# Layer 0: the skip term as the first product of TensorE's sums, and ScalarE copies the sums of passes 0 to 2 too

## The diff under test

A 128x128 diagonal matrix per channel tile, `identity * skip[:, 0, j]`, is built by VectorE at the start of layer 0 of every image, ahead of the first scan. It lies in a row of the working memory that is free then. The sums of passes 0 to 2 begin with the product of this matrix with `u[:, j]`, in the same place of TensorE's queue where the later passes have identity times `y[:, j]`. VectorE's collect is gone; ScalarE copies `YACC` to `y` after every pass.

```diff
@@ -200,6 +200,8 @@
         source0, state0 = room[:, 9:14, :], room[:, 14:22, :]
         b_ring0, c_ring0 = room[:, 29:33, :], room[:, 33:36, :]
 
+        skip_diag = flat(8, 9, J * P).rearrange("p (j m) -> p j m", j=J)
+
         delta1 = room[:, 0:3, :]
         csum = [room[:, 3:7, :], room[:, 7:11, :]]
         delta_cols = room[:, 11:13, :]
@@ -236,7 +238,7 @@
                  "b_line0", "b_line1", "b_line2", "c_line0", "c_line1",
-                 "decay", "source", "scan", "spread", "weigh", "weigh_pool", "sum",
+                 "skip_diag", "decay", "source", "scan", "spread", "weigh", "weigh_pool", "sum",
                  "dcol", "cs", "drows", "dcols", "gate", "source1", "gated", "gated_last", "ones", "scan1", "hsum", "weigh1", "sum1",
                  "yinit", "yev", "ysum", "cen", "sq", "rs", "nrm", "aff", "gat", "res"]
         S = {n: semaphore("s_" + n) for n in names}
@@ -532,16 +534,17 @@
                 i, j, n = UNITS[g]
                 if n == 0 and i * J + j > 0:
                     before = i * J + j - 1
-                    if before < J:
-                        pe.wait_ge(S["yev"], at("yev", (0, 0, before), b))
-                    else:
-                        pe.wait_ge(S["ysum"], at("ysum", (before // J, before % J), b))
+                    pe.wait_ge(S["ysum"], at("ysum", (before // J, before % J), b))
                 if g == 0 and b > 0:
                     pe.wait_ge(S["ev"], at("ev", ("out", 1, 0), b - 1))
-                if n == 0 and i > 0:
+                if n == 0 and i == 0:
+                    pe.wait_ge(S["skip_diag"], at("skip_diag", j, b))
+                if n == 0:
 
                     for h in range(2):
-                        nc.tensor.matmul(bank[:, YACC + h, :], identity[:, :], y[:, j, halves(h)],
+                        weights = skip_diag[:, j, :] if i == 0 else identity[:, :]
+                        before = u if i == 0 else y
+                        nc.tensor.matmul(bank[:, YACC + h, :], weights, before[:, j, halves(h)],
                                          start=True, stop=False)
 
             def sum_states(b, g):
@@ -554,7 +557,7 @@
                     for line in range(2):
                         part = lines_in(SCANS[i][1], h, 2, line)
                         ins = nc.tensor.matmul(dst[line][part], identity[:, :], src[line][part],
-                                               start=(i == 0 and n == 0 and line == 0), stop=(n == N - 1 and line == 1))
+                                               start=False, stop=(n == N - 1 and line == 1))
                 ins.then_inc(S["sum"], note("sum", (i, j, n)))
 
             def put_off(g):
@@ -834,7 +837,7 @@
                 for g in range(len(UNITS) + 2):
                     if g < len(UNITS):
                         i, j, n = UNITS[g]
-                        if n == 3 and i * J + j > J:
+                        if n == 3 and i * J + j > 0:
                             collect(b, i * J + j - 1)
                         decay(b, g)
                     if g == 1:
@@ -1220,12 +1223,15 @@
                 nc.vector.tensor_tensor(state, state, whole(WORK[0]), ALU.mult).then_inc(
                     S["weigh"], note("weigh", UNITS[g]))
 
-            def collect(b, j):
-                dve.wait_ge(S["sum"], at("sum", (0, j, N - 1), b))
-                nc.vector.scalar_tensor_tensor(y[:, j, :], u[:, j, :], skip[:, 0, j:j + 1], whole(YACC),
-                                               ALU.mult, ALU.add).then_inc(S["yev"], note("yev", (0, 0, j)))
+            def skips(b):
+                if b > 0:
+                    dve.wait_ge(S["ev"], at("ev", ("z", 1, J - 1, 1), b - 1))
+                for j in range(J):
+                    nc.vector.tensor_scalar(skip_diag[:, j, :], identity[:, :], skip[:, 0, j:j + 1], None,
+                                            ALU.mult).then_inc(S["skip_diag"], note("skip_diag", j))
 
             def scans0(b):
+                skips(b)
                 for g in range(len(UNITS) + 1):
                     if g < len(UNITS):
                         scan(b, g)
@@ -1235,10 +1241,6 @@
                     if g == 3 and b > 0:
                         residual(b - 1, 1, 0)
                         residual(b - 1, 1, 1)
-                    if g == len(UNITS):
-                        continue
-                    if n == 1 and 1 <= i * J + j <= J:
-                        collect(b, i * J + j - 1)
 
             def scans1(b):
                 nc.vector.memset(bank[:, HSUM, 0:1], 1.0).then_inc(S["ones"], note("ones", 0))
```

## The program it belongs to

```python
def _selective_scan(u, delta, A, Bs, Cs, D):        # one of K = 8 directions, N = 16 states
    def step(h, inp):
        ul, dl, bl, cl = inp
        dA = jnp.exp(dl[..., None] * A)
        h = dA * h + (dl * ul)[..., None] * bl[:, :, None, :]
        y = jnp.einsum('bkdn,bkn->bkd', h, cl)
        return (h, y)
    _, ys = jax.lax.scan(step, h0, (uL, dL, BL, CL))
    y = jnp.moveaxis(ys, 0, -1)
    return y + D[None, :, :, None] * u              # the skip term

# layer 0, x of (8, 32, 32, 192), DI = 384 channels, L = 1024 places
xc = silu(depthwise_conv3x3(xc) + conv_b)           # u of the kernel
...
out_y = _selective_scan(xs, delta, A, Bsx, Csx, Ds.reshape(K, DI))
...
y = y0 + y1 + y2 + y3 + y4 + y5 + y6 + y7           # each brought back to the order of xc
y = (y - mu) * rsqrt(var + 1e-05) * ln_w + ln_b     # over the channels
y = y * silu(z)
return y @ W_out.T

x = x + layer0(_gn(x))
x = x + layer1(_gn(x))                              # a similar layer, not touched
```

## The kernel as it stood

| | |
|---|---|
| time, median of 3 runs | 15642.82 us (15638.57 to 15650.55) |
| span of the profiled execution | 15638.3 us |
| granted TensorE clock, mean of the span | 0.946 |
| VectorE busy | 14604.3 us, 93% |
| GpSimd busy | 13820.4 us, 88% |
| TensorE busy | 12948.2 us, 83% |
| ScalarE busy | 8897.0 us, 57% |
| ScalarE idle ahead of its decays, ended by VectorE's scan | 3258.4 us |
| VectorE idle ahead of the first scan of the second image, ended by GpSimd | 7.90 us |

### Profiler output for the unedited kernel

How to read it: one execution, slowest core, us unless ns; L and a number is a source line. 1 busy time by engine, 2 the same in 40 slices (tenths; PEclk the granted TensorE clock), 3 DMA queues, 4 the chain that set the end, 5 groups by cost and what they waited for, 6 DMA issues and landing times.

```text
span 15638.3 us, 128313 instructions
## 1 busy us (share of the span) xinstructions
PE 12948.2 (83%) x42560; PEld 7615.4 (49%) x42560; DVE 14604.3 (93%) x8593; ACT 8897.0 (57%) x8571; POOL 13820.4 (88%) x5892
## 2 busy tenths in 40 slices
PE   7887888878888788887888878888788887888878
PEld 4553355533555335553355533555335553355533
DVE  8998989989899899998999989999899998999988
ACT  4455745457454674556744567445674456744567
POOL 7997979979799798997989978899788997889978
PEclk8999999999999999999999999999999999999999
DMA  5662256622566225662256622566225662256622
GB/s 180 211 214 104 86 180 213 211 101 86 185 212 211 100 84 187 214 210 98 82 193 212 210 95 81 193 213 213 93 78 199 213 211 92 76 200 213 211 87 77
DMA packets 696921, 2473.06 MB, mean 158 GB/s; under 512 B 79292, under 2 KB 101064, under 8 KB 696264
## 3 DMA queue, kind: packets, MB, share of 16 engines
q1 hardware_dynamic: 696264, 2464.85, 45.9%
HBM read 2448.81 MB, written 15.73 MB: 158 GB/s over the span
## 4 chain that ended last, share of the span: by engine, by line
POOL 47%; issue 18%; DVE 13%; PE 11%; DMA 7%; ACT 3%; DVEq 0%; POOLq 0%; SPq 0%; ACTq 0%
POOL room L1043 24%; POOL room L1086 7%; DMA room<-bc_rows 7%; POOL room L1052 5%; POOL room L1078 4%; POOL room L1089 4%; DVE room L1279 4%; DVE room L1212 3%; PE bank L621 3%; POOL room L1033 3%; DVE room L1220 3%; PE bank L556 2%; PE bank L407 2%; DVE u L1169 1%; DVE room L1299 1%
## 5 line engine op out<-in xcount | busy, mean ns | idle before, releaser
L1043 POOL TENSOR_TENSOR room<-room 128x1024 f32<-128x1024 f32 x3072 | 7161.8, 2369 | 0.6
L1212 DVE TENSOR_TENSOR_SCAN room<-bank,room 128x1024 f32<-128x1024 f32 x3072 | 6936.5, 2278 | 75.7 <-POOL room L1043 71.7
L556 PE MATMUL bank<-room,identity 128*128 128x256 f32 x24576 | 5985.2, 389 | 188.5 <-DVE room L1220 188.5
L556 PEld LDWEIGHTS bank<-room,identity 128*128 128x128 f32 x24576 | 4758.9, 195 | 1333.5 <-DVE room L1220 269.6
L825 ACT ACTIVATE bank<-room,a 128x1024 f32<-128x1024 f32 x3072 | 3411.3, 1115 | 3273.9 <-DVE room L1212 3258.4
L621 PE MATMUL bank<-room,identity 128*128 128x512 f32 x6144 | 3011.5, 641 | 860.8 <-DVE room L1299 728.4
L1279 DVE TENSOR_TENSOR_SCAN room<-bank,room 128x1024 f32<-128x1024 f32 x1536 | 3431.5, 2274 | 54.1 <-POOL room L1086 33.6
L1220 DVE TENSOR_TENSOR room<-room,bank 128x1024 f32<-128x1024 f32 x2304 | 2764.1, 1200 | 387.3 <-PE bank L526 374.1
L621 PEld LDWEIGHTS bank<-room,identity 128*128 128x128 f32 x6144 | 1204.8, 204 | 2667.3 <-issue 1257.2
L1086 POOL TENSOR_TENSOR room<-room 128x1024 f32<-128x1024 f32 x768 | 2224.3, 2919 | 56.2 <-ACT room L908 26.7
L1052 POOL TENSOR_TENSOR room<-room 128x1024 f32<-128x1024 f32 x768 | 1817.1, 2366 | 344.1 <-DVE room L1212 343.0
(11 more groups left out here) (115 smaller groups left out, 8767.1 us busy)
## 6 DMA issues: line engine op xcount, KB each, us to landing
room<-bc_rows SPq DMA_DIRECT2D x4608, 512.0 KB, 4.4
wx<-in_w_x SPq DMA_DIRECT2D x65, 162.0 KB
bc_rows<-xdbl SPq DMA_DIRECT2D x72, 128.0 KB, 5.3
pictures<-in_x SPq DMA_DIRECT2D x8, 768.0 KB, 10.9
out_x<-pictures SPq DMA_DIRECT2D x8, 768.0 KB, 7.2
win<-in_w_in SPq DMA_DIRECT2D x16, 288.0 KB, 6.1
room<-in_w_in SPq DMA_DIRECT2D x16, 288.0 KB, 5.0
room<-in_w_out SPq DMA_DIRECT2D x16, 288.0 KB, 5.6
```

What stands on the lines that cost most here:

```text
L556: ins = nc.tensor.matmul(dst[line][part], identity[:, :], src[line][part], start=(i == 0 and n == 0 and line == 0), stop=(n == N - 1 and l ...
L1043: nc.gpsimd.tensor_tensor(source0[:, g % SOURCES, :], du0[:, j, :], b_ring0[:, g % BROWS, :], ALU.mult).then_inc(S["source"], note("source ...
L1212: nc.vector.tensor_tensor_scan(run(state0[:, g % STATES, :]), run(whole(DECAY0[g % 2])), run(source0[:, g % SOURCES, :]), 0.0, ALU.mult, A ...
```

## On the chip

New time over old: 0.9955, so close to no change.

The kernel with the change takes 15575.11 us (median of 4 runs, 15560.53 to 15583.04), against 15645.6 us for the kernel before (4 runs): a ratio of 0.9955, with a 95% interval of 0.9942 to 0.9968.

A forecast was written before the change was run, and what follows sets the result against it. VectorE, 93% busy, was taken to bound the kernel where the change acts. From 15642.8 us, 30.6 us of collects came off and about 2 us for TensorE was added: 15614 us, range 15597 to 15637 us.

The forecast's parts named there:

- VectorE loses 24 collects of 1.275 us, and all of it comes off the path.: VectorE's queue in passes 0 to 2: collects lying between scans that nothing else delays go, saving 30.6 us.
- The diagonal matrices cost 0.2 us each and hide in the wait for the first source.: Ahead of an image's first scan: 24 small VectorE products fit its 7.90 us wait for GpSimd, counted as nothing.
- TensorE's product fits into idle time, so it costs nothing or up to 8 us.: Starts of passes 0 to 2: 1.98 us of products fit idle gaps of 3.91 and 2.83 us; about 2 us lost.
- At the start of an image the product reaches over by about 1 us, if the clock is low.: TensorE's 2.83 us gap: products take about twice 1.98 us at the lower clock; given back at most once per image.
- Passes 0 to 2 become like the other 21.: All images: the changed passes take the form of the later ones; no size of its own was given.
- The strongest way to the other side: the product holds back x_proj or dt_proj: Starts of passes 0 to 2: next spread row 1.3 us or more late, 31 us in all, about 15643 us; no separate chance.

## Afterwards

### Why the prediction was wrong

**The main cause.** The change made the kernel 70 us faster (ratio 0.9955, 0.9942 to 0.9968), and it did so in two ways. VectorE no longer collects the sums of passes 0 to 2, which spares it 24.9 us of work between the two profiled executions, whose spans differ by 57.1 us. And TensorE has a shorter gap and a product in it where it used to stand idle, which keeps its clock up, so that VectorE waits less for it: VectorE's idle time fell by the other 32.2 us. With the copies moved to ScalarE alone the kernel was 38 us faster (ratio 0.9972). With the product alone, its result overwritten, and VectorE's collect kept, it was 40 us faster (ratio 0.9973), with VectorE's busy time the same to 0.1 us and its idle time 48.5 us shorter in the profiled execution.

**How the product pays.** In the kernel before, TensorE had nothing to do for about 4 us at the starts of passes 1 and 2: it had spread the row of C for n = 1, and its next product waited for VectorE, which had the collect to do and a scan and a weighing behind it. At the start of pass 1 of the first image the gap ends at 145.98 us. The windows view of the kernel before gives each stretch, its length, the busy time of the engines, and as the third number from the end the granted TensorE clock, here 1.00 and 0.50:

```profile
142.10:143.80 1.70, 0.00 (x0) 0.00 (x0) 1.70 (x2) 0.00 (x0) 0.00 (x0) 1.00 0.90 190
143.80:150.60 6.80, 4.62 (x11) 3.58 (x12) 6.42 (x4) 2.80 (x5) 5.73 (x3) 0.50 0.91 217
```

TensorE had done nothing since 142.07 us, the granted clock fell from 2.4 to 1.2 GHz at 143.8 us, and it stayed down for 6.8 us. In that stretch lie x_proj (the product of `u` with `wx`; 2.87 us where it takes 1.52 at the full clock) and sums, all ahead of the next spread row in TensorE's queue, and VectorE then waited for that row. The timeline of VectorE in the kernel before:

```profile
145.75 4.47 DVE L1212 TENSOR_TENSOR_SCAN room<-bank,room 128x1024 f32<-128x1024 f32 x2
152.05 1.22 DVE L1220 TENSOR_TENSOR room<-room,bank 128x1024 f32<-128x1024 f32 x1 [1.83 <-PE bank L526]
```

With the change, passes 1 and 2 of the first image have a granted clock of 1.00 throughout and take 48.7 and 49.9 us instead of 51.8 and 54.2. The Trainium skill, "TensorE: Matmul & The Clock Gate", section "Why this matters for your kernels", advises against idle gaps between bursts of matmuls, because TensorE's clock then drops to its lower rate; this case's trace agrees, with the fall at 143.8 us inside the gap.

**What it adds up to.** Over the eight images, the traces show (us; passes 1 to 3 go from the first scan of pass 1 to that of pass 4, and passes 4 to 23 from there to the last scan):

| kernel | passes 1 to 3 | of them at the lower clock | VectorE's idle time ahead of their weighings | passes 4 to 23 |
|---|---|---|---|---|
| before | 1281.4 | 187.7 | 83.1 | 7969.9 |
| with the change | 1204.4 | 68.3 | 35.7 | 7982.6 |
| copies on ScalarE alone | 1218.6 | 99.0 | 49.0 | 7983.6 |
| product alone | 1219.0 | 30.7 | 21.5 | 7984.7 |
| product alone, in passes 1 and 2 | 1239.1 | 75.1 | 41.8 | 7982.5 |
| product of 64 columns in each half | 1267.6 | 150.2 | 69.4 | 7984.3 |

With the product alone, passes 1 to 3 are 62.4 us shorter, and 61.6 us of that is idle time ahead of the weighings. With the change they are 77.0 us shorter: 47.4 us of idle time, and 24 collects at 1.2 us. The more of the passes runs at the full clock, the less VectorE waits, in all six kernels. In passes 4 to 23, which no edit touches, each of the five edited kernels takes 12 to 15 us longer than the kernel before, so not all of the gain stays.

**Point by point.**

- *VectorE loses 24 collects of 1.275 us, and all of it comes off the path.* Right, and slightly overpriced: a collect overlaps its neighbours, and from the start of a weighing to the next scan the timeline has 2.31 us with a collect and 1.11 without, so 1.2 us each and 29 in all. The copies on ScalarE alone gained 38 us (28 to 59 us). Their trace shows where more than the collects came from: VectorE's busy time fell by 26.2 us and its idle time by 13.1 us, as TensorE's gap behind the collect was 2.72 us instead of 3.91 at the start of pass 1 of the first image, and the clock was low for 99.0 instead of 187.7 us of passes 1 to 3.
- *The diagonal matrices cost 0.2 us each and hide in the wait for the first source.* The size was off, 0.281 us, 5.4 us in all over the launch; the place was right. VectorE's scans waited 4.7 us less with them in front (75.7 to 71.0).
- *TensorE's product fits into idle time, so it costs nothing or up to 8 us.* This is the step that failed. It did fit, and the path was checked for delay only. That the idle time itself had a price was not seen, so VectorE's 387.3 us of waiting for spread rows stayed in the sum untouched; it fell to 354.8. The term was put at a loss of about 2 us. It is a gain of 40 us by itself, and of about 32 on top of the copies (70 less 38). The row quoted already held the sign of it: x_proj at the first change of pass was read for its 3.91 us of idle time, and not for its own 2.87 us, about twice its duration at the full clock.
- *At the start of an image the product reaches over by about 1 us, if the clock is low.* It did not. In the trace with the change it takes 1.88 us at the start of the second image, TensorE then stands idle for 0.96 us, and pass 0 takes 68.5 us there, as before.
- *Passes 0 to 2 become like the other 21.* Stated, but not priced. Had it been, stretches cut at the pass starts would have pointed to more than the collects: in the first image of the kernel before, passes 1 to 3 took 51.8, 54.2 and 52.9 us and pass 4 took 50.4, which is 7.7 us over three times pass 4, or 62 us in eight images. Not all of that stays: in the second image passes 0 to 3 took 230.0 us before and 219.6 after, 10.4 less, but the whole of its layer 0, first scan to last, fell by only 6.8 us (1222.4 to 1215.6). The clock is low at other places of the later passes, and 3.6 us are given back there.
- *The strongest way to the other side: the product holds back x_proj or dt_proj (the product of `xdbl` with `wdt`).* It did not. In the kernel with the change dt_proj of pass 2 starts after an idle time of 0.59 us, so the product ended in time.

**What stays open.** A product of only 64 columns in each half (0.66 us instead of 1.98), in the same place, still gained 25 us (ratio 0.9985, 0.9975 to 0.9994, or 9 to 39 us). Its one trace fits the clock: low for 150.2 us of passes 1 to 3, between the 187.7 of the kernel before and the 30.7 with the full product, and falling as before at the start of pass 1 of the first image. But that execution was one of the longer ones, and the interval overlaps that of the full product (27 to 56 us). So how the gain grows with the filled time isn't settled, and it isn't ruled out that a part of it comes from the order of the instructions or the early write to the sums. Why the clock is low for longer in the later passes of the edited kernels is open too.

### What to carry to other kernels

Where TensorE is not the bottleneck but another engine waits for its small products, its idle gaps are not free: look at the granted clock of the stretch and at the duration of the first products behind each gap, and compare them with the same products elsewhere. When work moves into such a gap, price both the work and the clock. And when a change makes some passes like the others, measure both kinds of pass from start to start before summing up instructions; the difference between them is a first estimate of what is to be had. Then look at the passes that the change leaves alone, since here they gave back 12.7 us of 77.0.

### What the runs showed that was not expected

- A product whose result is overwritten made the kernel 40 us faster, and TensorE, with 96 more matmul records, was busy for 21.5 us less (12948.2 to 12926.7 us).
- The first image is not like the others. In the kernel before, pass 1 took 51.8 us there at a granted clock of 0.93, and 55.1 us at 0.88 in the second image; a reading of the first image alone understates what the later ones lose.
- Put into passes 1 and 2 alone, the product gained 47 us (0.9958 to 0.9982), which can't be told from the 40 us with pass 0 as well (0.9964 to 0.9983).
- The kernel before differs from chip to chip and launch to launch by more than its first three runs told. On the chip of the copies alone and the product alone its median was 15638.85 us (15624.07 to 15655.16), and on that of the other two experiments 15650.63 us (15638.13 to 15656.37), so each experiment is set against the kernel before on its own chip.
